# A leaf sweep on VectorE with its shift, its signed root and its guard of the minors rearranged

### What is the reference?

```python
# x: [128, 64, 128], adj: [64, 64]
x = x + L0_gnn(layernorm(x), adj)    # two relu(adj @ (x W + b)), then LSTMs over windows of 1, 2, 3 and 4 nodes
x = x + L0_ffn(layernorm(x))         # 32 experts of width 32, the best one for each token
x = x + L1_gnn(layernorm(x), adj)    # below
x = x + L1_ffn(layernorm(x))         # 8 experts of width 512, the best two for each token

def L1_gnn(features, A):
    deg = A.sum(0) + A.sum(1) - diagonal(A)
    d = where(deg > 0, rsqrt(deg), 0)
    L_norm = d[:, None] * (diag(deg) - A) * d[None, :]
    _, U = eigh(L_norm)                              # 64 x 64, signs as the library gives them
    h = relu(einsum('mn,bnd->bmd', U.T, features) @ W1 + b1)
    return einsum('nm,bmd->bnd', U, h @ W2 + b2)
```

### Which lines change?

Three parts of a sweep are written otherwise. The row DD plus the shift constant KAP, which opened a sweep, is kept in a new row WK that is filled at the end of the sweep before (and once ahead of the first). The refinement of the square root takes the sign and the half into its factors, so that its last instruction gives the signed root plus L5 at once; the diagonal of the 2 x 2 steps is computed from a row V that was prepared earlier instead of from QW. The lower bound 1e-37 of the minors MM is replaced by an upper bound 1e37 of their reciprocals in the three instructions that use them. The parity flags (L14, PAR) move to other places in the sweep.

```diff
-        lf = sb("lf", [NODES, 42, LEAF + 1])
+        lf = sb("lf", [NODES, 43, LEAF + 1])
-            (L0, L1, L2, L3, L4, L5, L6, L7, L8, L9, L10, L11, L12, L13, L14, L15, KAP, PAR) = range(24, 42)
+            (L0, L1, L2, L3, L4, L5, L6, L7, L8, L9, L10, L11, L12, L13, L14, L15, KAP, PAR, WK) = range(24, 43)
...
@@ -666,6 +666,7 @@
                 ch(v.tensor_scalar(lrow(W2, 1), lrow(W2, 1), one(KAP), None, ALU.mult))
                 ch(v.tensor_scalar(lrow(DD), lrow(W1), one(KAP), None, ALU.mult))
                 ch(v.tensor_tensor(lrow(B, 1), lrow(W2, 1), lrow(W2, 1), ALU.mult))
+                ch(v.tensor_scalar(lrow(WK), lrow(DD), one(KAP), None, ALU.add))
 
             def leaf_sweeps(lc, count):
 
@@ -675,8 +676,7 @@
 
                 for _ in range(count):
 
-                    yield from after(lc.made(v.tensor_scalar(lrow(W3), lrow(DD), one(KAP), None, ALU.add)))
-                    yield from after(lc.made(v.tensor_tensor(lrow(W1, 1), lrow(W3, 1), lrow(W3, 0, m1), ALU.mult)))
+                    yield from after(lc.made(v.tensor_tensor(lrow(W1, 1), lrow(WK, 1), lrow(WK, 0, m1), ALU.mult)))
                     yield from after(lc.made(absolute(lrow(W1, 1), lrow(W1, 1))))
                     yield from after(lc.made(v.scalar_tensor_tensor(lrow(T1, 1), lrow(W1, 1), 2.0 ** -48, lrow(B, 1), ALU.mult, ALU.is_lt)))
 
@@ -698,34 +698,34 @@
                     v.tensor_scalar(one(L12), one(L10), 1.5, None, ALU.is_gt)
                     yield from after(lc.made(v.scalar_tensor_tensor(one(L6), one(L5), one(L5), one(L4), ALU.mult, ALU.add)))
 
-                    v.tensor_scalar(one(L7), one(L5), 0.0, 0.5, ALU.is_ge, ALU.subtract)
-                    v.tensor_scalar(one(L8), one(L6), 2.0, None, ALU.mult)
+                    sign = lc.made(v.tensor_scalar(one(L7), one(L5), 0.0, 0.5, ALU.is_ge, ALU.subtract))
                     v.tensor_scalar(lrow(T2), lrow(ST), one(L1), one(L12), ALU.is_equal, ALU.mult)
                     yield from after(lc.made(v.tensor_scalar(one(L9).bitcast(I32), one(L6).bitcast(I32), 0.5, HALF_EXPONENT, ALU.mult, ALU.add)))
+                    lc.wait(sign)
+                    v.tensor_scalar(one(L8), one(L6), one(L7), 2.0, ALU.mult, ALU.mult)
+                    v.tensor_scalar(one(L7), one(L7), 0.5, None, ALU.mult)
                     v.tensor_scalar(lrow(T3), lrow(OHL), one(L11), None, ALU.mult)
                     v.tensor_scalar(lrow(NW), lrow(T2), -1.0, 1.0, ALU.mult, ALU.add)
+                    v.tensor_tensor(lrow(V), lrow(DD), lrow(T2), ALU.mult)
                     v.tensor_tensor(lrow(BW), lrow(B), lrow(T2), ALU.mult)
                     v.scalar_tensor_tensor(STEPS0[:, :, 0, 1], lrow(B), -1.0, lrow(T2), ALU.mult, ALU.mult)
                     yield from after(lc.made(v.reciprocal(one(L13), one(L9))))
                     v.scalar_tensor_tensor(lrow(KEEP), lrow(T3), 0.0, lrow(NW), ALU.is_equal, ALU.mult)
                     yield from after(lc.made(v.scalar_tensor_tensor(one(L14), one(L13), one(L6), one(L9), ALU.mult, ALU.add)))
-                    v.tensor_scalar(one(L9), one(L14), 0.5, None, ALU.mult)
+                    v.scalar_tensor_tensor(one(L9), one(L14), one(L7), one(L5), ALU.mult, ALU.add)
+                    v.tensor_tensor(lrow(V), lrow(V), lrow(NW), ALU.add)
                     yield from after(lc.made(v.reciprocal(one(L13), one(L14))))
                     root = lc.made(v.scalar_tensor_tensor(one(L13), one(L13), one(L8), one(L9), ALU.mult, ALU.add))
-                    yield from after(root)
-
-                    root = lc.made(v.scalar_tensor_tensor(one(L13), one(L13), one(L7), one(L5), ALU.mult, ALU.add))
                     yield from after(root)
                     yield from after(lc.made(v.reciprocal(one(L13), one(L13))))
                     yield from after(lc.made(v.scalar_tensor_tensor(one(L13), one(L13), one(L4), one(L2), ALU.mult, ALU.subtract)))
                     v.tensor_scalar(one(L14), lrow(DD, 0, 1), one(L13), 0.0, ALU.add, ALU.is_gt)
                     v.tensor_tensor(one(L15), lrow(DD, 0, 1), lrow(DD, 1, 2), ALU.is_lt)
-                    done = lc.made(v.scalar_tensor_tensor(lrow(QW), lrow(DD), one(L13), lrow(T2), ALU.add, ALU.mult))
+                    v.scalar_tensor_tensor(lrow(QW), lrow(DD), one(L13), lrow(T2), ALU.add, ALU.mult)
+                    done = lc.made(v.scalar_tensor_tensor(STEPS0[:, :, 0, 0], lrow(T2), one(L13), lrow(V), ALU.mult, ALU.add))
                     yield from after(done)
 
-                    v.tensor_tensor(one(L14), one(L14), one(L12), ALU.mult)
-                    yield from after(lc.made(v.tensor_tensor(STEPS0[:, :, 0, 0], lrow(QW), lrow(NW), ALU.add)))
-                    v.scalar_tensor_tensor(one(L14), one(L15), one(L11), one(L14), ALU.mult, ALU.add)
+                    flag = lc.made(v.tensor_tensor(one(L14), one(L14), one(L12), ALU.mult))
                     v.tensor_copy(STEPS1[:, 0:1, :, :], STEPS0[:, 0:1, :, :])
                     for far, steps in ((1, STEPS0), (2, STEPS1), (4, STEPS1)):
                         n = LEAF - far
@@ -735,15 +735,17 @@
                             terms = lc.made(v.tensor_tensor(TERMS[:, c, 0:n], later, earlier, ALU.mult))
                         yield from after(terms)
                         if far == 1:
+                            lc.wait(flag)
+                            v.scalar_tensor_tensor(one(L14), one(L15), one(L11), one(L14), ALU.mult, ALU.add)
+                        if far == 2:
                             v.scalar_tensor_tensor(one(L14), one(L1), 0.0, one(L14), ALU.is_equal, ALU.mult)
+                        if far == 4:
+                            v.tensor_scalar(one(L14), one(L14), -2.0, 1.0, ALU.mult, ALU.add)
                         yield from after(lc.made(v.tensor_tensor(STEPS1[:, far:, :, :], TERMS[:, 0, 0:n], TERMS[:, 1, 0:n], ALU.add)))
-                        if far == 1:
-                            v.tensor_scalar(one(L14), one(L14), -2.0, 1.0, ALU.mult, ALU.add)
-                        if far == 2:
-                            v.tensor_tensor(one(PAR), one(PAR), one(L14), ALU.mult)
                     n = LEAF // 2
                     yield from after(lc.made(v.tensor_tensor(TERMS[:, 0, 0:n, 0, :], STEPS1[:, n:, 0, :], STEPS1[:, 0:n, :, 0], ALU.mult)))
                     v.tensor_copy(lf[:, PP, 1:n + 1], STEPS1[:, 0:n, 0, 0])
+                    v.tensor_tensor(one(PAR), one(PAR), one(L14), ALU.mult)
                     yield from after(lc.made(v.tensor_tensor(lf[:, PP, n + 1:], TERMS[:, 0, 0:n, 0, 0], TERMS[:, 0, 0:n, 0, 1], ALU.add)))
                     v.tensor_tensor(lrow(GA), lf[:, PP, 1:LEAF + 1], lf[:, PP, 0:LEAF], ALU.mult)
                     psq = lc.made(v.tensor_tensor(lf[:, SQP, :], lf[:, PP, :], lf[:, PP, :], ALU.mult))
@@ -751,12 +753,11 @@
                     v.tensor_tensor(lrow(GA), lrow(GA), lrow(T2), ALU.mult)
                     done = lc.made(v.tensor_tensor_scan(lf[:, MM, :], lf[:, BW, :], lf[:, SQP, :], 0.0, ALU.mult, ALU.add))
                     yield from after(done)
-                    yield from after(lc.made(v.tensor_scalar(lf[:, MM, :], lf[:, MM, :], 1e-37, None, ALU.max)))
                     v.tensor_tensor(lrow(A1, 1), lrow(BW, 1), lrow(MM, 0, m1), ALU.mult)
                     yield from after(lc.made(v.reciprocal(lf[:, RM, :], lf[:, MM, :])))
-                    v.tensor_tensor(lrow(A1, 1), lrow(A1, 1), lrow(RM, 1), ALU.mult)
-                    v.tensor_tensor(lrow(A2, 1), lf[:, MM, 2:LEAF + 1], lrow(RM, 1), ALU.mult)
-                    yield from after(lc.made(v.tensor_tensor(lrow(GA), lrow(GA), lrow(RM), ALU.mult)))
+                    v.scalar_tensor_tensor(lrow(A1, 1), lrow(RM, 1), 1e37, lrow(A1, 1), ALU.min, ALU.mult)
+                    v.scalar_tensor_tensor(lrow(A2, 1), lrow(RM, 1), 1e37, lf[:, MM, 2:LEAF + 1], ALU.min, ALU.mult)
+                    yield from after(lc.made(v.scalar_tensor_tensor(lrow(GA), lrow(RM), 1e37, lrow(GA), ALU.min, ALU.mult)))
                     v.tensor_tensor(lrow(A1, 1), lrow(A1, 1), lrow(A2, 1), ALU.mult)
                     v.tensor_tensor(lrow(B, 1), lrow(B, 1), lrow(KEEP, 1), ALU.mult)
                     done = lc.made(v.tensor_tensor(lrow(V), lrow(QW), lrow(GA), ALU.subtract))
@@ -764,6 +765,7 @@
                     v.tensor_tensor(lrow(B, 1), lrow(B, 1), lrow(A1, 1), ALU.add)
                     v.tensor_tensor(lrow(DD), lrow(DD), lrow(V), ALU.subtract)
                     yield from after(lc.made(v.tensor_tensor(lrow(W1), lf[:, V, 1:LEAF + 1], lrow(T2), ALU.mult)))
+                    v.scalar_tensor_tensor(lrow(WK), lrow(DD), one(KAP), lrow(W1), ALU.add, ALU.add)
                     yield from after(lc.made(v.tensor_tensor(lrow(DD), lrow(DD), lrow(W1), ALU.add)))
 
             ask(v.tensor_copy(YQ[:, :], QB[UP, 0:1]))
```

(2 more changed lines are left out.)

### Where does the old version spend its time?

The page is one execution under the profiler, slowest core; times in us unless marked ns, Lnnn a source line. Parts: engine busy times, 40 slices in busy tenths (PEclk is TensorE's granted clock), DMA queues, the critical chain, the costliest instruction groups (busy, mean ns, idle before and its releaser), DMA issues.

```text
span 1653.1 us, 20499 instructions
## 1 busy us (share of the span) xinstructions
PE 1299.3 (79%) x4822; PEld 811.3 (49%) x4822; DVE 1229.8 (74%) x6116; ACT 679.4 (41%) x1364; POOL 378.5 (23%) x401
## 2 busy tenths in 40 slices
PE   3566663787776789989899999997888159999960
PEld 3555553333344443467533333336777148888840
DVE  7888887899989995534798898773666438888854
ACT  2222231554343444431333333332444148888840
POOL 1000000000000000331710000000577726666660
PEclk8555555898988889988899999998889579999985
DMA  9219940000000000000410000000111157777749
GB/s 344 86 45 338 333 136 1 0 0 0 1 0 1 0 1 0 0 1 0 169 36 0 1 0 0 0 1 2 42 53 53 49 171 238 247 248 242 250 127 299
DMA packets 96841, 145.52 MB, mean 88 GB/s; under 512 B 17409, under 2 KB 73889, under 8 KB 95713
## 3 DMA queue, kind: packets, MB, share of 16 engines
q1 hardware_dynamic: 87648, 125.53, 24.1%
q0 software_dynamic: 9088, 18.89, 3.2%
HBM read 76.34 MB, written 67.99 MB: 87 GB/s over the span
## 4 chain that ended last, share of the span: by engine, by line
PE 57%; DVE 27%; POOL 4%; issue 4%; ACT 4%; DMA 2%; SPq 1%; POOLq 0%; ACTq 0%; DVEq 0%
PE PS L1695 8%; PE PS L1685 7%; PE PS L1625 6%; PE PS L1632 6%; PE PS L1786 4%; PE PS L1788 4%; PE PS L1787 4%; POOL slots L516 4%; PE PS L1687 2%; PE PS L1723 2%; PE PS L1733 2%; PE PS L1568 2%; PE PS L1664 1%; DVE REC L847 1%; ACT sc L1341 1%
## 5 line engine op out<-in xcount | busy, mean ns | idle before, releaser
L1625 PE MATMUL PS<-Hh,WL 128*128 x504 | 225.6, 600 | 59.2 <-ACT CX L1392 42.1
L1625 PEld LDWEIGHTS PS<-Hh,WL 128*128 128x128 f32 x504 | 105.8, 214 | 172.9 <-issue 161.0
L523 POOL DMA_INDIRECT shares_out<-NXT,SEND x156 | 159.5, 1023 | 116.0 <-DVE NXT L1298 76.5
L478 POOL TENSOR_TENSOR X<-X,Hh 128x512 f32<-128x512 f32 x16 | 26.5, 1692 | 688.2 <-DVE Hh L966 688.2
L1429 ACT ACTIVATE CX<-PS,B 128x512 f32<-128x512 f32 x128 | 87.2, 685 | 189.0 <-PE PS L1687 188.9
L516 POOL DMA_INDIRECT slots<-XROW,SLOT x128 | 123.9, 968 | 90.7 <-DVE SLOT L1215 50.4
L1695 PE MATMUL PS<-CX,W 128*128 128x512 f32 x256 | 141.9, 641 | 0.0
L1632 PE MATMUL PS<-NX,WL 128*128 128x512 f32 (+1 forms) x288 | 123.1, 575 | 22.8 <-DVE NX L966 22.8
L1315 DVE TENSOR_TENSOR HIDL<-NX,HIDH 128x512 fp32r<-128x512 f32 x156 | 109.1, 699 | 42.2 <-ACT NX L1487 38.4
L1685 PE MATMUL PS<-Hh,W 128*128 (+1 forms) x256 | 133.2, 602 | 1.2 <-ACT WL L1410 0.9
L1486 ACT ACTIVATE HIDH<-PS,BT 128x512 fp32r<-128x512 f32 x156 | 107.3, 688 | 35.1 <-PE PS L1788 23.4
(11 more groups left out here) (461 smaller groups left out, 3014.6 us busy)
## 6 DMA issues: line engine op xcount, KB each, us to landing
slots<-LG SPq DMA_DIRECT2D x30, 1188.0 KB, 16.3
W1T<-wsplit SPq DMA_DIRECT2D x39, 512.0 KB
W2T<-wsplit SPq DMA_DIRECT2D x39, 512.0 KB, 4.5
XR<-slots SPq DMA_DIRECT2D x39, 264.0 KB, 2.7
XROW<-shares_out SPq DMA_DIRECT2D x16, 512.0 KB, 6.9
X<-xT SPq DMA_DIRECT2D x4, 1024.0 KB, 10.5
W<-f1w SPq DMA_DIRECT2D x2, 2048.0 KB, 12.1
wsplit<-W1T SPq DMA_DIRECT2D x8, 512.0 KB, 2.9
```

Source lines behind the costliest of these rows:

```text
L523: g.indirect_dma_start(shares_out, bass.IndirectOffsetOnAxis(ap=SEND[:, k % SENDS, q:q + 1], axis=0), BACK[:, k % 2, q * P:(q + 1) * P], N ...
L1625: ins = mm(wide(PS[:, 4 * u + k, :], p), WIH[:, p - 1, k, :], window(p, i, u, t), start=True, stop=(t == 0))
```

### How long did it take before?

| | |
|---|---|
| median of 3 runs | 1654.45 us (1646.11 to 1654.82) |
| profiled execution: its time, its span | 1654.87 us, 1653.1 us |
| busy: TensorE, VectorE, ScalarE | 79%, 74%, 41% of the span |
| chain that ended last | TensorE 57%, VectorE 27%, GpSimd 4% |
| mean granted TensorE clock | 0.842 of full speed |

### What was expected?

Beside the LSTMs VectorE was taken to set the pace until pieces run out, then TensorE. About 8 us more in lengths 1 to 3 less 9 in length 4 gave about -1 us: 1653 us, range 1643 to 1662.

### Faster or slower?

Change in run time: +0.91%.

The changed kernel takes 1665.39 us (median of 4 runs, 1664.97 to 1669.69) against 1654.4 us before: a ratio of 1.0091, with a 95% interval of 1.0062 to 1.0121. It is slower by 11 us, above the upper end of the forecast range. The profiled execution is the longest of the four, 1669.69 us (span 1667.9 us), 4 us above the others; it lies 14.8 us above the profiled execution before.

The account below looks back on a forecast made before the run.

Parts of the forecast that it names:

- A sweep shortens by 0.5 us: Leaf sweep on VectorE: four chained steps removed, up to 1.08 us, less 0.56 us for instructions; 11.36 to 10.86 us.
- the 0.56 us forecast: Cost per sweep of about seven instructions added or made slower, at 0.08 us each.
- The sweeps beside the experts gain nothing: 16 sweeps beside the first feed-forward network: the 8 us gained only lengthens VectorE's 8.2 us wait for TensorE; none counted.
- Lengths 1 to 3 carry about 8 us more: LSTM window lengths 1 to 3: 558 pieces of 0.350 us, 195.3 us, instead of 576 of 0.325 us, 187.2 us.
- Length 4 gives back 9 of 17.6 us: LSTM window length 4: loses 54 pieces, 17.6 us; 9 us counted, since TensorE sets the pace there.
- The strongest way to the other side, 1662 us: Sweeps beside LSTMs stay at 11.36 us; lengths 1 to 3 carry 204 instead of 187 us; slower had chance 0.12.

### Why was the prediction wrong?

The forecast was 1653 us, no change; 1665.39 us was measured, 11 us (0.9%) more than before. **The main cause is where the sweeps' work stands, not how much of it there is.** VectorE takes a fixed number of sweep pieces, a portion, ahead of each LSTM instruction; the LSTMs go through window lengths 1, 2, 3 and 4 in turn. With 31 instead of 35 pieces to a sweep, a piece is longer, and the portions were left as they were. In all, the sweeps beside the LSTMs took less time, 157.8 instead of 162.9 us. But 157.8 instead of 141.8 us of sweep time stand ahead of TensorE's first matmul for windows of 4 nodes, in the stretch where VectorE sets the pace (busy for 92.88 of the 100 us from 520 to 620 us before, TensorE for 78.11); that matmul starts at 621.4 instead of 602.8 us. With the changed sweep as it is and portions of 9 and 6 instead of 10 and 7 it starts at 606.7 us, and the kernel takes 1651.31 us; with the old portions and 73 empty pieces dealt in, it starts at 608.0 us and the kernel takes 1655.12 us.

Point by point:

- *A sweep shortens by 0.5 us.* Over-sized: an undisturbed sweep went from 11.36 to 11.07 us, 0.28 us. The four removed steps were taken at 0.27 us each. By the starts in the timeline, the opening step was worth 0.27 us, the fold of the sign into the root 0.25 us and the guard of the minors 0.20 us, but the merge of QW and the diagonal only 0.05 us, since the new instruction stands in the same step; 0.77 us in all. That leaves 0.49 us, by difference, for the added and dearer instructions, near the 0.56 us forecast.
- *The sweeps beside the experts gain nothing.* Right. VectorE's wait for TensorE after handing over the eigenvalues grew from 8.2 to 14.5 us, and from the end of the LSTMs to the end of the program it took 942.5 us before and 944.7 us after.
- *Lengths 1 to 3 carry about 8 us more.* The mechanism is the one measured, and this is the step that failed: the term was 8 us, and the trace has 16.0 us. One part is the length of a piece: it went to 11.07/31 = 0.357 us, not 0.350 us. The larger part is the number of pieces. Of the 576 pieces in lengths 1 to 3 of the kernel before, the last 14 stood behind VectorE's last instruction that ScalarE's work for length 3 waits for, and that work releases TensorE, so 562 x 0.324 = 182 us stood ahead of that release. All 558 of the new ones do, 558 x 0.357 = 199 us. That is 17 us more by the undisturbed sweep. In the trace, where counting steps fill part of the waits, a piece took 141.8/562 = 0.252 us before and 157.8/558 = 0.283 us after. The removal of the last pieces in length 3 had been booked as a saving and was none.
- *Length 4 gives back 9 of 17.6 us.* Over-sized: it gave back 6.0, from TensorE's first matmul for it to its end 101.8 instead of 107.8 us. With two sweeps left out of the kernel before, it took 101.7 us. TensorE sets the pace there, 96.26 of 101.82 us busy.
- *The strongest way to the other side, 1662 us.* It is near the measured time, and its 17 us more in lengths 1 to 3 are near the 16.0 us of the trace, but by luck. It needed a sweep that stays at 11.36 us; with the sweep as measured its own reckoning gives 12 us (199 less 187), and the rest came from the 14 pieces that stood behind the release of TensorE.

The sum of the traces is 16.0 us more sweep time and 2.5 us more waiting by VectorE ahead of length 4, a term that the forecast did not have, less 6.0 us in length 4: 12.6 us at the end of the LSTMs, with the rounding. The two profiled executions differ by 14.8 us in all, the medians by 11 us.

The Trainium skill, in "VectorE: DVE Perf Modes", section "Rules for kernel authors", advises to minimize the number of operations, not of semaphores. Here a sweep has one instruction more (6151 against 6116 on VectorE for 34 sweeps, and one ahead of them) and four chained steps fewer, while two waits for steps issued earlier were added; an undisturbed sweep is 0.28 us shorter. The instruction that adds the shift constant cost 0.27 us with the wait behind it when it opened the sweep; at the end of the sweep, with no wait before the next instruction, it costs 0.15 us. On operands this small the measurement decides against the rule.

What stays open is VectorE's waiting ahead of length 4: between 13.8 and 25.6 us over the kernel before, the changed one and five variants of them. The old sweep in portions of 11 and 8 had 156.6 us of sweep time there, almost the 157.8 us of the changed kernel, but waited 6.3 us less, started length 4 at 613.2 us and took 1655.28 us in all, 10 us less than the changed kernel. In the changed kernel, 5.74 us of the waiting are three waits for ScalarE in the last 24 us ahead of length 4 (2.06, 1.70 and 1.98 us), the last of them with no sweep piece left to fill it; the kernel before and the old sweep in larger portions have no wait above 0.4 us in their last 24 us ahead of it. So the place of the sweep time explains the 16.0 us in the trace, and moving it back removes the loss; but the same sweep time in the same place did not bring the loss to the old sweep, and what sets the waiting was not isolated.

### What carries over to other kernels?

Where one chain is dealt out by counting steps into the gaps of another, a change of the number of steps is a change of the schedule: reckon the time of a portion, not of the chain, and set the portions anew. Price a removed step by where it stood: here 5 us less sweep time beside the LSTMs came with a kernel 11 us slower, as sweep time moved from a stretch paced by TensorE into one paced by VectorE. When pieces at the end of a stretch are booked as a saving, look first whether the next engine is released ahead of them.

### What did the runs show of the hardware?

A group of matmuls that TensorE started after waiting for VectorE could take twice as long as the next group of its kind. The timeline of TensorE after the change has two groups of the same 8 matmuls (start us, us, instruction, idle before and its releaser):

```profile
594.82 4.85 PE L1634 MATMUL PS<-NX,WL 128*128 128x336 f32 x8 [3.88 <-DVE NX L968]
...
602.47 2.42 PE L1634 MATMUL PS<-NX,WL 128*128 128x336 f32 x8
```

In the stretches of these two groups, by busy time, the granted clock (third column from the end) was 0.50, which is 1.2 GHz, and 1.00, which is 2.4 GHz:

```profile
594.80:599.40 4.60, 4.58 (x8) 2.86 (x9) 3.14 (x24) 1.62 (x3) 0.00 (x0) 0.50 0.00 2
602.50:604.90 2.40, 2.40 (x10) 1.67 (x9) 1.21 (x16) 1.61 (x3) 0.00 (x0) 1.00 0.00 0
```

The first group came after 3.88 us of idle time of TensorE, which waited for VectorE, and took twice as long. The kernel before has such groups too: one took 4.85 us after 3.18 us of idle time. In the changed kernel VectorE then waited for ScalarE, and once more ahead of length 4:

```profile
600.27 0.51 DVE L959 TENSOR_TENSOR RS<-RS,CX 128x336 f32<-128x336 f32 x1 [2.06 <-ACT CX L1394]
...
605.51 0.51 DVE L959 TENSOR_TENSOR RS<-RS,SQ 128x336 f32<-128x336 f32 x1 [1.70 <-ACT SQ L1394]
...
619.56 0.51 DVE L959 TENSOR_TENSOR RS<-RS,SQ 128x336 f32<-128x336 f32 x1 [1.98 <-ACT SQ L1394]
```

That these waits come from the clock, and that the clock fell because of the idle time, was not isolated.
